# Expert weights read from DRAM per slot instead of held in SBUF, and a ring of fifteen adjacency units with thirty of 32 tiles split

### Which function is being tuned?

```python
def reference(x, adj, weight, bias, route_id, Wi, bi, Wr, br, Ws, bs, Wo, bo):
    x = x + gnn(layernorm(x), adj, weight, bias)
    return x + ffn(layernorm(x), route_id, Wi, bi, Wr, br, Ws, bs, Wo, bo)

def gnn(x, adj, weight, bias):          # x 4096 x 128, adj 4096 x 4096, all f32
    h = proj(mobius_add(proj(mobius_matvec(weight, x)), proj(expmap0(bias))))
    support = adj @ logmap0(h)          # the large product
    h = proj(expmap0(support))
    return proj(expmap0(relu(logmap0(h))))

def ffn(x, route_id, Wi, bi, Wr, br, Ws, bs, Wo, bo):
    route = repeat(route_id, 64)        # 64 groups of 64 tokens, each with one of 16 experts
    h = relu(x @ Wi.T + bi)             # 4096 x 256
    for l in range(2):
        shared = h @ Ws[l].T + bs[l]
        routed = h @ Wr[l, route].T + br[l, route]   # 256 x 256 per expert
        h = relu(shared + routed + h)
    return h @ Wo.T + bo
```

### What was edited?

The tensor weff and its loads are gone. The experts lie in DRAM as 17 contiguous records (the last one zero) of 128 x 1028 floats; SyncE reads each slot's expert number from the table and loads its record into one of four buffers f_r, which VectorE adds to the shared weights. The ring has fifteen units instead of seven, and the parts adj_hi and adj_lo have six places instead of four. Thirty of 32 tiles are split instead of 28, and the last buffer holds two tiles. The bias row is loaded with a semaphore of its own ahead of the adjacency units, of which seven are issued ahead of the small loads and eight behind.

```diff
-PART = 4
+PART = 6
-SPLIT = CHUNKS - 1
-HALVES = SPLIT * SUBS
-RING = HALVES // 2
+HALVES = CHUNKS * SUBS - 1
+SPLIT_TILES = HALVES * SK
+SPLIT_QUADS = (SPLIT_TILES + 3) // 4
+RING = HALVES
+
+FIRST_UNITS = 7
...
-        raw = sb("raw", [P, RING * SW + CW])
-        weff = sb("weff", [P, LAYERS * KH, E1, HB])
+        raw = sb("raw", [P, RING * SW + SW])
...
+        f_r = [sb(f"f_r{n}", [P, LAYERS * KH * HB]) for n in range(4)]
         f_w = [sb(f"f_w{n}", [P, LAYERS * KH * HB]) for n in range(4)]
...
-            for r in range(RING):
+            sp.dma_start(b_bc[:, :], bias.rearrange("(a n) -> a n", a=1).to_broadcast([P, D])).then_inc(b_loaded, 16)
+
+            def load_first(r):
                 sp.dma_start(unit[r], adj_t[0, :, r * SW:(r + 1) * SW]).then_inc(unit_loaded[r], 16)
+
+            for r in range(FIRST_UNITS):
+                load_first(r)
...
-            sp.dma_start(last, adj_t[0, :, SPLIT * CW:]).then_inc(last_loaded, 16)
-
-            def load_experts(lk):
-                sp.dma_start(weff[:, lk, 0:EXPERTS, :], wr_t[:, lk, :, :]).then_inc(wr_loaded[lk], 16)
-
-            load_experts(0)
+            for r in range(FIRST_UNITS, RING):
+                load_first(r)
+            sp.dma_start(last, adj_t[0, :, HALVES * SW:]).then_inc(last_loaded, 16)
...
-                    if isinstance(b, int) and b * HALVES + h - RING < HALVES:
-                        sp.wait_ge(first_used, b * HALVES + h - RING + 1)
+                    if isinstance(b, int) and b == 1:
+                        sp.wait_ge(first_used, h + 1)
                     else:
-                        sp.wait_ge(lo_made, (b - 1) * HALVES + h - RING + 1)
+                        sp.wait_ge(lo_made, (b - 2) * HALVES + h + 1)
...
             blocks(sp, load_block)
-            for lk in range(1, LAYERS * KH):
-                load_experts(lk)
-
+            def load_slot(s, n):
+
+                value = registers(mybir.EngineType.SP, dve_rows, s, 1, EXPERTS)[0]
+                wait(sp, w_summed, s - 3)
+                sp.dma_start(f_r[n][:, :], wr_t[bass.ds(value, 1), :, :].rearrange("a p n -> (a p) n")).then_inc(wr_loaded[n], 16)
+
+            sp.wait_ge(meta_ready, 1)
             sp.wait_ge(half_used, (BLOCKS - 1) * HALVES)
+            for s in range(4):
+                load_slot(s, s)
             sp.wait_ge(x2t_stored, (BLOCKS - 2) * 16)
             for n in range(H0_PARTS - 4, H0_PARTS):
                 h0_waits(sp, n)
             sp.dma_start(x2t, x2t_dram[:, 0:N - 2 * ROWS]).then_inc(x2t_loaded, 16)
+            with sp.Fori(1, SLOTS // 4) as quad:
+                for n in range(4):
+                    load_slot(quad * 4 + n, n)
...
                 if g == 0:
-                    dve.wait_ge(wload, 16 * WLOADS)
+                    dve.wait_ge(b_loaded, 16)
...
-            def expert_weights(e, q):
-                V.tensor_tensor(f_w[q][:, :].rearrange("p (k n) -> p k n", n=HB),
-                                weff[:, :, bass.ds(e, 1), :].rearrange("p k a n -> p k (a n)"),
-                                ws[:, :, :], ALU.add).then_inc(w_summed, 1)
+            def expert_weights(slot, q):
+                dve.wait_ge(wr_loaded[q], (slot - q) * 4 + 16)
+                V.tensor_tensor(f_w[q][:, :], f_r[q][:, :], ws[:, :, :].rearrange("p k n -> p (k n)"), ALU.add).then_inc(w_summed, 1)
...
-            dve.wait_ge(meta_ready, 1)
-            dve.wait_ge(ws_made, LAYERS * KH + 1)
-            for lk in range(LAYERS * KH):
-                dve.wait_ge(wr_loaded[lk], 16)
-            first_values = [registers(mybir.EngineType.DVE, dve_rows, s, 1, EXPERTS) for s in range(2)]
             post(BLOCKS - 1, 1, 2, work[:, 0, :])
             post(BLOCKS - 1, 1, 3, work[:, 0, :])
             dve.wait_ge(half_used, (BLOCKS - 1) * HALVES)
-            expert_weights(first_values[0][0], 0)
+            dve.wait_ge(ws_made, LAYERS * KH)
+            expert_weights(0, 0)
...
-                        if c == SPLIT:
-                            if k == 0:
+                        if half == HALVES:
+                            if k_in == 0:
                                 pe.wait_ge(last_loaded, b * 16 + 16)
...
```

More of the change, by code:

```diff
@@ L178, in build @@
             adj_hi = sb_split("adj_hi", [P, PART, SW])
-            xt_hi = sb_split("xt_hi", [P, SPLIT * CK, D])
-            xt_lo = sb_split("xt_lo", [P, SPLIT * CK, D])
+            xt_hi = sb_split("xt_hi", [P, SPLIT_TILES, D])
+            xt_lo = sb_split("xt_lo", [P, SPLIT_TILES, D])
         h0 = sb("h0", [P, KH, N])
         x2t_late = sb("x2t_late", [P, 2 * ROWS])
+        f_r = [sb(f"f_r{n}", [P, LAYERS * KH * HB]) for n in range(4)]
         f_w = [sb(f"f_w{n}", [P, LAYERS * KH * HB]) for n in range(4)]
@@ L207, in build @@
         w_loaded = sem("w_loaded")
+        b_loaded = sem("b_loaded")
         wload = sem("wload")
         route_loaded = sem("route_loaded")
-        wr_loaded = [sem(f"wr_loaded{lk}") for lk in range(LAYERS * KH)]
+        wr_loaded = [sem(f"wr_loaded{n}") for n in range(4)]
         pool_step = sem("pool_step")
@@ L325, in build, with halves_of, quad_of, unit_full @@
         unit = [raw[:, r * SW:(r + 1) * SW] for r in range(RING)]
-        last = raw[:, RING * SW:RING * SW + CW]
+        last = raw[:, RING * SW:RING * SW + SW]
+        def halves_of(c):
+            return [h for h in range(c * SUBS, (c + 1) * SUBS) if h < HALVES]
+        def quad_of(g):
+            return slice(4 * g, min(4 * g + 4, SPLIT_TILES))
         def part_of(par, half):
             return ((1 - par) * (HALVES % PART) + half) % PART
-        def unit_full(b, half):
-            return (2 * b + half // RING + 1) * 16
+        def unit_full(b):
+            return b * 16 + 16
         def h0_at(n):
@@ L345, in h0_waits @@
             eng.wait_ge(h0_on_dve if n in H0_ON_DVE else h0_on_act, len(made))
-        WLOADS = 6
+        WLOADS = 5
         QUADS = KT // 4
@@ L374, in _ @@
             load_xt(3)
-            for r in range(RING):
+            sp.dma_start(b_bc[:, :], bias.rearrange("(a n) -> a n", a=1).to_broadcast([P, D])).then_inc(b_loaded, 16)
+            def load_first(r):
                 sp.dma_start(unit[r], adj_t[0, :, r * SW:(r + 1) * SW]).then_inc(unit_loaded[r], 16)
+            for r in range(FIRST_UNITS):
+                load_first(r)
             sp.dma_start(r_int[:, 0:GROUPS], route.rearrange("(a n) -> a n", a=1).to_broadcast([GROUPS, GROUPS])).then_inc(route_loaded, 16)
             sp.dma_start(r_int[:, GROUPS:GROUPS + 1], route.rearrange("(n a) -> n a", a=1)).then_inc(route_loaded, 16)
-            sp.dma_start(b_bc[:, :], bias.rearrange("(a n) -> a n", a=1).to_broadcast([P, D])).then_inc(wload, 16)
             sp.dma_start(wi_sb[:, :], wi_t).then_inc(wload, 16)
@@ L384, in _ @@
             sp.dma_start(ws[:, :, :], ws_t).then_inc(wload, 16)
-            sp.dma_start(last, adj_t[0, :, SPLIT * CW:]).then_inc(last_loaded, 16)
-            def load_experts(lk):
-                sp.dma_start(weff[:, lk, 0:EXPERTS, :], wr_t[:, lk, :, :]).then_inc(wr_loaded[lk], 16)
-            load_experts(0)
+            for r in range(FIRST_UNITS, RING):
+                load_first(r)
+            sp.dma_start(last, adj_t[0, :, HALVES * SW:]).then_inc(last_loaded, 16)
             def load_block(b, par):
+                if isinstance(b, int) and b == 0:
+                    return
@@ L394, in load_block @@
                 for h in range(HALVES):
-                    if isinstance(b, int) and b == 0 and h < RING:
-                        continue
-                    if isinstance(b, int) and b * HALVES + h - RING < HALVES:
-                        sp.wait_ge(first_used, b * HALVES + h - RING + 1)
-                    else:
-                        sp.wait_ge(lo_made, (b - 1) * HALVES + h - RING + 1)
-                    sp.dma_start(unit[h % RING], adj_t[bass.ds(b, 1), :, h * SW:(h + 1) * SW].rearrange("a p n -> (a p) n")
-                                 ).then_inc(unit_loaded[h % RING], 16)
@@ L404, in load_block @@
[L404 to L407, removed]
-            blocks(sp, load_block)
-            for lk in range(1, LAYERS * KH):
-                load_experts(lk)
+                    if isinstance(b, int) and b == 1:
+                        sp.wait_ge(first_used, h + 1)
+                    else:
+                        sp.wait_ge(lo_made, (b - 2) * HALVES + h + 1)
@@ new lines, in load_block @@
+                    sp.dma_start(unit[h], adj_t[bass.ds(b, 1), :, h * SW:(h + 1) * SW].rearrange("a p n -> (a p) n")
+                                 ).then_inc(unit_loaded[h], 16)
+                sp.wait_ge(native_used, b)
+                sp.dma_start(last, adj_t[bass.ds(b, 1), :, HALVES * SW:].rearrange("a p n -> (a p) n")
+                             ).then_inc(last_loaded, 16)
+            blocks(sp, load_block)
+            def load_slot(s, n):
+                value = registers(mybir.EngineType.SP, dve_rows, s, 1, EXPERTS)[0]
```

(49 more changed lines are left out.)

### Where does the old version spend its time?

The page is one execution under the profiler, slowest core; times in us unless marked ns, Lnnn a source line. Parts: engine busy times, 40 slices in busy tenths (PEclk is TensorE's granted clock), DMA queues, the critical chain, the costliest instruction groups (busy, mean ns, idle before and its releaser), DMA issues.

```text
span 341.6 us, 6578 instructions
## 1 busy us (share of the span) xinstructions
PE 323.3 (95%) x1685; PEld 250.1 (73%) x1685; DVE 278.3 (81%) x767; ACT 232.6 (68%) x569; POOL 90.9 (27%) x130
## 2 busy tenths in 40 slices
PE   6967989999999999999999999999799999999896
PEld 6954434786886886886877868854399999999842
DVE  3997998789989889898889898864759999999433
ACT  1796794696876967958958958717557777777600
POOL 3100000033432031122310320311258666666000
PEclk9999999999999999999999999999899999999999
DMA  6999987999999999999999999995050000000023
GB/s 193 417 374 407 337 303 235 311 369 374 332 324 414 376 348 404 373 366 411 331 384 392 332 407 384 352 419 227 0 182 6 2 0 0 0 0 0 2 95 152
DMA packets 22757, 88.26 MB, mean 258 GB/s; under 512 B 3152, under 2 KB 3664, under 8 KB 21072
## 3 DMA queue, kind: packets, MB, share of 16 engines
q1 hardware_dynamic: 21616, 84.34, 65.7%
q0 software_dynamic: 1120, 3.67, 3.0%
HBM read 84.33 MB, written 3.67 MB: 258 GB/s over the span
## 4 chain that ended last, share of the span: by engine, by line
PE 75%; DVE 7%; SPq 5%; issue 4%; DMA 3%; ACT 3%; POOL 2%; POOLq 0%; DVEq 0%; ACTq 0%
PE banks L1295 12%; PE banks L1297 12%; PE banks L1296 12%; PE banks L1360 11%; PE banks L1368 10%; PE banks L1274 8%; PE banks L1400 4%; DMA ws<-ws_t 3%; PE banks L1283 2%; DVE xm L695 2%; POOL ga L462 1%; PE banks L1329 1%; ACT adj_hi L566 1%; PE banks L1259 1%; DVE adj_lo L996 1%
## 5 line engine op out<-in xcount | busy, mean ns | idle before, releaser
L996 DVE TENSOR_TENSOR adj_lo<-raw,adj_hi 128x1024 fp32r<-128x1024 f32 x98 | 116.5, 1228 | 16.7 <-ACT adj_hi L566 14.1
L566 ACT ACTIVATE adj_hi<-raw 128x1024 fp32r<-128x1024 f32 x98 | 102.3, 1065 | 33.1 <-DMA raw<-adj_t 19.8
L1295 PE MATMUL banks<-adj_hi,xt_hi 128*128 128x512 f32 x196 | 80.5, 411 | 0.4 <-DVE adj_lo L996 0.4
L1297 PE MATMUL banks<-adj_hi,xt_lo 128*128 128x512 f32 x196 | 76.5, 391 | 0.0
L1296 PE MATMUL banks<-adj_lo,xt_hi 128*128 128x512 f32 x196 | 76.4, 390 | 0.0
L1122 DVE TENSOR_TENSOR f_w<-weff,ws 128x1028 f32<-128x1028 f32 x40 | 49.4, 1237 | 5.7 <-POOL f_h L494 2.6
L494 POOL COPY f_h<-h 128x128 f32 x80 | 46.6, 613 | 25.3 <-PE banks L1360 17.7
L1295 PEld LDWEIGHTS banks<-adj_hi,xt_hi 128*128 128x128 f32 x196 | 36.8, 188 | 9.4 <-issue 1.9
L1296 PEld LDWEIGHTS banks<-adj_lo,xt_hi 128*128 128x128 f32 x196 | 36.9, 188 | 8.8 <-issue 1.7
L1297 PEld LDWEIGHTS banks<-adj_hi,xt_lo 128*128 128x128 f32 x196 | 36.8, 188 | 8.0
L1360 PE MATMUL banks<-f_h,f_w 128*128 128x128 f32 x320 | 42.2, 275 | 0.2 <-issue 0.2
(11 more groups left out here) (210 smaller groups left out, 380.0 us busy)
## 6 DMA issues: line engine op xcount, KB each, us to landing
raw<-adj_t SPq DMA_DIRECT2D x112, 512.0 KB, 6.1
weff<-wr_t SPq DMA_DIRECT2D x4, 2056.0 KB, 17.9
raw<-adj_t SPq DMA_DIRECT2D x8, 1024.0 KB, 8.0
xm<-x SPq DMA_DIRECT2D x4, 512.0 KB, 6.6
xt_in<-x_t SPq DMA_DIRECT2D x4, 512.0 KB, 8.3
xr<-x POOLq DMA_DIRECT2D x8, 256.0 KB, 8.1
x2t_dram<-x2t_out POOLq DMA_DIRECT2D x6, 256.0 KB, 6.9
xm<-x2t_dram SPq DMA_DIRECT2D x1, 1536.0 KB, 6.8
```

The costliest lines, as they stand in the source:

```text
L566: nc.scalar.activation(adj_hi[:, part_of(par, h), :], unit[h % RING], ACT.Copy).then_inc(hi_made, 1)
L996: V.tensor_tensor(adj_lo[:, at, :], unit[h % RING], adj_hi[:, at, :].bitcast(F32), ALU.subtract).then_inc(lo_made, 1)
L1295: T.matmul(bank[par][:, :], xt_hi[:, t, :], hi, start=(t == 0), stop=False)
L1297: mm = T.matmul(bank[par][:, :], xt_lo[:, t, :], hi, start=False, stop=False)
```

### How long did it take before?

| | |
|---|---|
| time, median of 3 runs | 340.9 us (340.23 to 341.32) |
| profiled execution, its own time | 343.04 us |
| profiled execution, span | 341.6 us |
| granted TensorE clock, mean | 0.994 |
| TensorE busy | 323.3 us (95%) |
| VectorE busy | 278.3 us (81%) |
| ScalarE busy | 232.6 us (68%) |
| GpSimd busy | 90.9 us (27%) |
| read from HBM | 84.33 MB |

### What did the forecast say?

The prediction took TensorE to bound the kernel from about 61 to 228 us. It summed 2.4 + 0.5 + 1.9 - 1.5 = 3.3 us less to 337.5 us, 8 times in 10 between 334.5 and 341.5.

### Did it help?

Change in run time: +3.1%.

The changed kernel takes 350.7 us (median of 4 runs, 350.16 to 354.2), the kernel before 340.67 us in the same runs: a ratio of 1.031, 95% interval 1.025 to 1.038. It is slower by 10.0 us. The profiled execution took 350.16 us, its span is 348.7 us.

What follows compares the result with a forecast made beforehand.

Steps and rivals of the forecast that it cites:

- TensorE bounds the blocks, and two tiles moved from native to split save 2.4 us: Blocks: TensorE bounds; split tile 0.68 us, native 0.86 us; two tiles save 0.35 us a block, 2.4 us in seven.
- The larger ring does nothing for the blocks: Blocks: a larger ring gains nothing, because TensorE does not wait there; no time counted.
- The earlier bias gives 0.5 us: Ahead of the first block: VectorE's 1.13 us wait for the last small load is avoided; 0.5 us counted.
- Without the wait for the expert weights TensorE wins 1.9 us ahead of the slots: After the last block: VectorE's 4.02 us wait goes; TensorE wins only its own wait, 1.9 us.
- Slot 4 is held by about 1.5 us because the load of its expert weights is queued behind the 1.5 MB read of x2t: Slots: slot 4's sum starts near 258 us instead of 255, holding its first layer; about 1.5 us lost.
- The rival for a slower end: a load a slot is too slow for four buffers: Slots: buffers turn over every 2.0 us instead of 1.79, adding about 8 us: 345.5 us; slower given 0.13.
- The sum: Whole kernel: 2.4 + 0.5 + 1.9 - 1.5 = 3.3 us less, 337.5 us.

Runs made afterwards that it cites:

- the second profile of before: The kernel before, unchanged, profiled a second time: 340.96 us, span 339.5 us; its first profiled execution took 343.04 us.
- the kernel with both moves: Changed kernel with VectorE's step on x2 behind unit 14's low part and x2t's read behind the slots' loads: 336.73 us, ratio 0.9864 to the kernel before.

### Why was the prediction wrong?

**The main cause.** The prediction was 337.5 us, faster; measured were 350.7 us against 340.67 us. The thirtieth tile is the reason: with fifteen split units in a block, the low part of the last one stands on VectorE behind the 2.8 us step that scales x2 of the block before and takes its statistics. TensorE needs that part for its last split tiles and waits for it, 9.2 us in all; the blocks come 25.07 us apart instead of 23.90 us, which makes 8.2 us over seven blocks. With that step put behind the low part, and nothing else altered, the kernel took 342.12 us and the pitch fell to 23.58 us; with 28 tiles split again and the rest of the change kept, 343.46 us and 23.90 us. So the place of the step costs 25.07 - 23.58 = 1.49 us a block, 10.4 us in seven, against the 2.4 us that the two tiles save. (By the time of blocks 1 to 7 as a whole it is 9.5 and 10.6 us in the two kernels with the step moved.)

**TensorE bounds the blocks, and two tiles moved from native to split save 2.4 us.** This is the step that failed. The price of the tiles was right: with VectorE's step moved, and the wait ahead of slot 4 (below) taken out too, the blocks took 164.62 us against 167.04 us before, 2.4 us less. Wrong was the assumption that TensorE would go on bounding them. It was read from the pitch of the blocks and from TensorE not waiting there, and the order of VectorE's work, which feeds it, was not taken into account. The four native tiles at a block's end were not only slow tiles: they gave VectorE 3.43 us in which TensorE needed nothing from it, and the 2.8 us step was hidden there. Cutting them to 1.72 us and adding a low part behind the step closed that cover. What was not the limit is VectorE's total work: with the step moved it did the same fifteen low parts a block at a pitch of 23.58 us.

**The larger ring does nothing for the blocks.** It held. With 28 tiles split and a ring of a whole block the pitch was 23.90 us, as with the ring of seven.

**The earlier bias gives 0.5 us.** The mechanism held: VectorE's first sum of the tangent vectors no longer waits for the last small load (1.13 us, 1.51 us in the second profile of before), but 0.55 us for ScalarE (timeline of the changed kernel: start us, us, engine, line, instruction, [idle before <- releaser]):

```profile
29.80 0.35 DVE L717 SCALAR_TENSOR_TENSOR xm<-b_bc,sc,xm 128x128 f32<-128x128 f32 x1 [0.55 <-ACT xm L582]
```

Block 0 ends 0.43 us earlier. That size is not shown to be the bias alone: in the five profiles of kernels with the early bias block 0 ended between 60.46 and 61.57 us (61.48 and 61.49 us before), and no run had this move by itself. Nor does it all reach the end of the blocks: in the two kernels with VectorE's step moved block 0 ended at 60.46 and 61.57 us, and block 7 at 226.21 and 226.19 us.

**Without the wait for the expert weights TensorE wins 1.9 us ahead of the slots.** It held: VectorE's wait for the weights (4.02 us, 3.64 us in the second profile) is gone, TensorE no longer waits there, and the stretch went from 20.67 to 18.65 us, 2.0 us. That the size fits so well is in part luck. In the profile that the estimate was read from the stretch took 22.74 us: there the granted clock fell to 0.50 of full speed, the lower of its levels (1.2 of 2.4 GHz), between 246 and 248 us, behind the wait of 1.94 us. In the second profile of the same kernel the wait was 1.56 us and the clock stayed at 1.00; some 0.3 us more came from the four matmuls behind the wait, which took 0.95 us there and 0.64 us in the changed kernel.

**Slot 4 is held by about 1.5 us because the load of its expert weights is queued behind the 1.5 MB read of x2t.** The mechanism was right and the size was off by a factor of more than two: TensorE waited 3.25 us, and the slots took 76.43 instead of 72.95 us. The read took 7.8 us to land where 6.8 us were reckoned, and the slot loads queued behind it up to 8.3 us instead of 4.6 us in the median. From the issue of the read to slot 4's sum it was 9.2 us (254.20 to 263.36 us) where 8 us had been reckoned (250 to 258 us), and slot 4 fell due 7.2 us after that issue (261.4 us), not 7.8 us: the two make 1.7 of the 1.75 us that were missed. With the read put behind the slots' loads the wait was gone and the kernel took 346.43 us. The Trainium skill (DMA: Bandwidth & Descriptors, section Queues, rings and completion order) states that on each DMA engine the descriptors of one ring are consumed in ring order; the trace agrees, the four loads that landed after 7.6 to 8.3 us were those issued from 1.5 us behind the 1.5 MB read on, and without the read ahead of it the first of them landed after 4.3 us.

**The rival for a slower end: a load a slot is too slow for four buffers.** The direction came true, the mechanism did not. A slot's load landed after 4.6 us in the median, not 6.1 us. SyncE's turn from one issue to the next, where nothing else held it, took 1.04 us (255.67 to 256.71 us: 0.34 us of issue and 0.70 us ahead of the next), where 0.7 us had been put in for both. Still, with the read of x2t out of its way the slots took 72.97 to 73.09 us against 72.95 us with all experts in SBUF. So reading the experts slot by slot (96.96 against 84.33 MB from HBM in the whole kernel) costs the slots between 0.02 and 0.14 us.

**The sum.** The prediction's figures are rounded (2 x (0.86 - 0.68) is 0.36 us, and 340.9 - 3.3 is 337.6 us); nothing hangs on that. Against the second profile of before, -0.43, +8.21, -2.02, +3.48 and -0.04 us make 9.2 us of span, where the medians differ by 10.0 us. The cause of the last 0.8 us is not shown; the executions of either kernel lie further apart than that (340.23 to 341.32 us, 350.16 to 354.2 us). With the two stalls taken out the kernel took 336.73 us. That this is close to the 337.5 us predicted does not confirm the prediction, which left out the one stall and counted 1.5 us for the other: without that term it would have been 336.0 us.

### What carries over to other kernels?

Before moving work onto a chain that feeds the bounding engine, write down the order in which the feeding engine does the work of one block, and see what stands ahead of the part that is needed last. A slow stretch of the bounding engine that needs nothing from the others may be the cover under which they do their long steps; shortening it pays only if those steps move as well. And a large read that nobody waits for soon belongs behind the small ones that the next stage waits for.

### What did the runs show of the hardware that was not expected?

An idle stretch of TensorE can cost more than its length, and not in every execution. Ahead of slot 4 TensorE waited 3.25 us in the changed kernel and 3.29 us in the one with VectorE's step moved. The two kernels' times of that place by windows of 2 us (window, its length, then busy us and instructions of PE, PEld, DVE, ACT and POOL, then PEclk, DMA share, GB/s), changed first:

```profile
264.00:266.00 2.00, 1.31 (x12) 1.34 (x13) 1.76 (x4) 0.51 (x2) 0.02 (x1) 1.00 0.95 319
266.00:268.00 2.00, 2.00 (x20) 2.00 (x19) 2.00 (x5) 1.58 (x5) 0.98 (x3) 1.00 0.87 247
```

```profile
254.00:256.00 2.00, 1.37 (x7) 1.40 (x8) 1.76 (x4) 0.24 (x1) 0.00 (x0) 0.68 0.88 313
256.00:258.00 2.00, 2.00 (x11) 2.00 (x11) 2.00 (x6) 0.60 (x3) 1.27 (x2) 0.50 0.90 243
```

With the granted clock at 1.00 (2.4 GHz) TensorE did 20 matmuls in 2 us, at 0.50 (1.2 GHz, the lower of its two levels) it did 11, and the slots took 76.43 us in the one and 78.10 us in the other. That is why the kernel with the step moved ended at 342.12 us and not lower: its slots cost 5.1 us more than those of the kernel with both moves (72.97 us), of which 3.3 us are the wait itself. Nine of its ten executions had a mean granted clock of 0.995 and took 341.72 to 342.38 us; the tenth had 0.999 and took 340.98 us. The Trainium skill (TensorE: Matmul & The Clock Gate, section What's actually happening) states that the array gets half of the clock's pulses after it has been idle. The second pair of rows agrees; the first shows a wait of 3.25 us behind which the clock stayed at 1.00.
